# Two masked convolution layers on eight cores: another order of loads, steps and totals

### What does this kernel compute?

```python
# x: (1, 16, 2048, 2048) f32; weights: (16, 6, 11) per layer, depthwise
def conv(x, w):            # L0_conv and L1_conv
    m = tril(ones(2048, 2048))
    y = depthwise_conv(where(m, x, 0), w, padding=((5, 0), (5, 5)))
    return where(m, y, 0)

def gn(v, G=8, eps=1e-5):  # mean and variance over 2 channels and the whole plane
    return (v - mean) / sqrt(var + eps)

x = x + conv(gn(x), L0_conv_weight)
x = x + conv(gn(x), L1_conv_weight)
return x
```

### Which lines change?

The banded weights of layer 0 are loaded second instead of fifth. ScalarE sums the upper pieces 5, 7, 9 and 11 instead of 7, 9, 11 and 13 (VectorE has the others). The totals matmul of layer 0 stands ahead of the last three early chunks instead of the last two. The two outer tiles are the first two steps of layer 0; the chunks of layer 0 are split in the order (0,0), (1,0), then the rest of channel 0 and of channel 1. The totals matmul of layer 1 stands between the first halves of the two steps, with a semaphore of its own for its being read; the second of them leaves its last psum bank, where the totals lie, for last. PLAN0 has the same letters in another order.

```diff
--- before.py
+++ after.py
@@ -46,9 +46,9 @@
 COVER = (9, 10)
 EARLY = ([cq for cq in EARLY_LOADS if cq[1] not in COVER] + [(ch, q) for q in COVER for ch in range(CPG)])
 NE = len(EARLY)
-LATE = [(ch, q) for ch in range(CPG) for q in range(FE)]
+LATE = [(ch, 0) for ch in range(CPG)] + [(ch, q) for ch in range(CPG) for q in range(1, FE)]
 NP0 = len(LATE)
-STATS_BEFORE = 2
+STATS_BEFORE = 3
 
 UP_PIECES = 8
 UP_WORDS = (W - 1) * H // 2 // (UP_PIECES * P)
@@ -57,7 +57,7 @@
 NOUT = NBIG - CPG + 1
 UP_LAST = 2
 UPS_AFTER_LOWS = 8
-UPS_SUMMED = (7, 9, 11, 13)
+UPS_SUMMED = (5, 7, 9, 11)
 
 PE_US = 17 / 2400.0
 DMA_BYTES_PER_US = 315e3
@@ -159,10 +159,9 @@
         continue
     BN_UPTO[_item] = len(pieces_of(words_of(_item))) + max(BN_UPTO.values(), default=0)
 
-STEPS0 = [(0, q) for q in range(-1, FE)] + [(1, q) for q in range(-1, FE)]
+STEPS0 = [(ch, -1) for ch in range(CPG)] + [(ch, q) for ch in range(CPG) for q in range(FE)]
 NS0 = len(STEPS0)
 FORMS = list(EARLY)
-assert LATE == [(ch, q) for ch, q in STEPS0 if q >= 0]
 STEPS1 = [(ch, q) for ch in range(CPG) for q in range(FE)] + [(ch, q) for q in range(FE, NQ) for ch in range(CPG)]
 SPLITS = STEPS1[CPG * FE:]
 NS1 = len(STEPS1)
@@ -243,8 +242,8 @@
 
 
 PLAN0 = """
-    whxABlruhsrlyzohvcdilkhYZpplfhpfppgoglifffpphkglggohffilppphkgoglifffhkglggohppilffgogkippokikffgpgp
-    pfpgpoifpppgkfgofifgkgfogifgkofigkoik
+    whxBAlshrrlyzchuvrlohodppilikhkffpglgphfYZpgoliffppphkglgohffilfpphkgoglgiffppgkhogliffgkgpopiffgkgp
+    ppofipfpgkgfogppipfgkfogfifgkgofigkoik
     """.replace(" ", "").replace("\n", "")
 
 UPPER_FIRST, UPPER_B = 4, 8
@@ -465,6 +464,7 @@
         s_flo = sem("early_split")
         s_sums1 = sem("sums1_ready")
         s_tot1 = sem("total1_in_psum")
+        s_tot1_read = sem("total1_read")
         s_sqrt1_in = sem("sqrt1_wanted")
         s_sqrt1 = sem("sqrt1_done")
         s_fix1 = sem("fix1_ready")
@@ -480,6 +480,7 @@
         @block.sync
         def _(sp):
             sp.dma_start(c32[:, :], cst).then_inc(s_cst, 16)
+            sp.dma_start(bands[:, 0], w_bands[0]).then_inc(s_bands0, 16)
             sp.dma_start(c16[:, :], cst16).then_inc(s_cst16, 16)
 
             def load_low(cq):
@@ -500,8 +501,6 @@
                     load_low(which)
                 else:
                     load_up(which)
-                if n == 1:
-                    sp.dma_start(bands[:, 0], w_bands[0]).then_inc(s_bands0, 16)
                 if n == 5:
                     sp.dma_start(bands[:, 1], w_bands[1]).then_inc(s_bands1, 16)
 
@@ -682,7 +681,7 @@
                     act.wait_ge(s_kw1, 1)
                     act.wait_ge(s_strip, k + 1)
                     scale = ZSM[ch] if q < 0 else ZS[ch]
-                    slot = sums_slot(ch, k % (NS0 // CPG))
+                    slot = sums_slot(ch, q + 1)
                     A.activation(parts(ch, q)[0][:, :, PAD:], ps0(k), ACT.Identity, scale=scale,
                                  accum_out=slot(0)).then_inc(s_zhi, 1)
                     squares(ps0(k), scale, slot, 1 if q < 0 else TPC).then_inc(s_junk, 1)
@@ -939,7 +938,8 @@
             dve.wait_ge(s_junk, NS0 + NE)
             V.tensor_reduce(SUMS1, acc[:].rearrange("p a c n -> p (a c) n"), AX.X, ALU.add).then_inc(s_sums1, 1)
             dve.wait_ge(s_tot1, 1)
-            link(V.tensor_copy(TOT1, small_ps("stats1", 4)))
+            V.tensor_copy(TOT1, small_ps("stats1", 4)).then_inc(s_tot1_read, 1)
+            dve.wait_ge(s_tot1_read, 1)
             v1, v2 = [TOT1[:, ch:ch + 1] for ch in range(CPG)], [TOT1[:, CPG + ch:CPG + ch + 1] for ch in range(CPG)]
             V.scalar_tensor_tensor(MZ, v1[0], INV_SN, CONST1, ALU.mult, ALU.add)
             link(V.scalar_tensor_tensor(E2, v2[0], INV_S2N, CONST2, ALU.mult, ALU.add))
@@ -1126,7 +1126,11 @@
                 n = len(plan1(s, (1,)))
                 plans_ahead[s] = plan, n
                 seen = set()
-                for b, t, cnt, wt, src, p0, width, o in plan[:n]:
+
+                last_bank = plan[n - 1][0]
+                for b, t, cnt, wt, src, p0, width, o in sorted(plan[:n], key=lambda m: m[0] == last_bank):
+                    if s == AHEAD - 1 and b == last_bank and b not in seen:
+                        pe.wait_ge(s_tot1_read, 1)
                     T.matmul(ps1(s)[:, t:t + cnt, o:o + width], wt, src[:, :, p0:p0 + width], start=b not in seen, stop=False)
                     seen.add(b)
 
@@ -1143,11 +1147,13 @@
                 elif u[0] == "step0":
                     step0(u[1])
                 elif u[1] < AHEAD:
+                    if u[1] == AHEAD - 1:
+                        psum_free(u)
+                        pe.wait_ge(s_sums1, 1)
+                        T.matmul(small_ps("stats1", 4), ones[:, :], SUMS1, start=True, stop=True).then_inc(s_tot1, 1)
                     ahead(u[1])
                     if u[1] < AHEAD - 1:
                         continue
-                    pe.wait_ge(s_sums1, 1)
-                    T.matmul(small_ps("stats1", 4), ones[:, :], SUMS1, start=False, stop=False, skip_group_check=True).then_inc(s_tot1, 1)
                     for s in range(AHEAD):
                         if s == 0 or STEPS1[s][0] != STEPS1[s - 1][0]:
                             pe.wait_ge(s_w, 4 * CPG - CPG + STEPS1[s][0] + 1)
```

### What did one profiled run look like?

The page is one execution under the profiler, slowest core; times in us unless marked ns, Lnnn a source line. Parts: engine busy times, 40 slices in busy tenths (PEclk is TensorE's granted clock), DMA queues, the critical chain, the costliest instruction groups (busy, mean ns, idle before and its releaser), DMA issues.

```text
span 435.8 us, 6046 instructions; the slowest of 8 cores (432.3 to 435.8 us)
## 1 busy us (share of the span) xinstructions
PE 405.1 (93%) x2332; PEld 258.4 (59%) x2332; DVE 225.6 (52%) x459; ACT 196.7 (45%) x240; POOL 55.2 (13%) x178
## 2 busy tenths in 40 slices
PE   4999799999999499995999995999999999999997
PEld 2795547877656155662555642566555677865665
DVE  2178496757766979889466525654342321111110
ACT  2342653596826548986249621634322221111123
POOL 1220321111000051232420000100000000000001
PEclk9977989999999799995999998999999999999999
DMA  7999999998729945152994000399999992223232
GB/s 182 325 301 333 317 326 327 330 336 294 251 70 240 175 122 147 48 151 60 205 242 153 0 2 0 132 202 199 264 192 189 201 290 98 108 111 126 92 122 96
DMA packets 15804, 80.15 MB, mean 184 GB/s; under 512 B 1952, under 2 KB 4384, under 8 KB 15008
## 3 DMA queue, kind: packets, MB, share of 16 engines
q1 hardware_dynamic: 15776, 79.77, 65.3%
HBM read 61.94 MB, written 34.59 MB: 221 GB/s over the span
## 4 chain that ended last, share of the span: by engine, by line
PE 79%; DMA 8%; DVE 7%; ACT 2%; issue 2%; SPq 1%; POOL 0%; POOLq 0%; DVEq 0%; ACTq 0%
PE psum L1013 73%; DMA big<-xs 5%; PE psum L1158 3%; DMA store<-xl 3%; PE psum L1075 2%; DVE store L923 2%; PE psum L1130 1%; DVE store L934 1%; ACT store L635 1%; DVE big L903 1%; DVE store L903 1%; ACT big L666 0%; SPq L487 0%; ACT store L686 0%; ACT junk L656 0%
## 5 line engine op out<-in xcount | busy, mean ns | idle before, releaser
L1013 PE MATMUL psum<-store,wparts 128*128 128x384 f16 (+36 forms) x1512 | 215.6, 302 | 0.9 <-DVE big L923 0.7
L1013 PEld LDWEIGHTS psum<-store,wparts 128*128 128x128 f16 x1512 | 136.1, 97 | 77.7 <-issue 1.3
L1013 PE MATMUL psum<-store,bands 128*128 128x384 f32 (+23 forms) x384 | 117.9, 456 | 8.7 <-DMA bands<-wb 4.4
L1013 PEld LDWEIGHTS psum<-store,bands 128*128 128x128 f32 x384 | 71.9, 200 | 42.1 <-issue 19.2
L763 DVE BATCH_NORM_STATS2 bn<-store 128x6 f32<-128x512 f32 (+4 forms) x88 | 43.9, 564 | 23.5 <-POOL store L556 23.3
L710 ACT ACTIVATE big<-psum,sc 128x512 f32<-128x512 f32 (+13 forms) x21 | 17.4, 828 | 76.6 <-PE psum L1013 75.9
L1013 PE MATMUL psum<-big,wparts 128*128 128x504 f16 (+5 forms) x162 | 39.0, 393 | 11.5 <-DVE store L903 6.2
L983 DVE TENSOR_SCALAR big<-psum,sc 128x896 f32<-128x896 f32 (+11 forms) x16 | 15.4, 960 | 61.3 <-PE psum L1013 61.3
L635 ACT ACTIVATE store<-store,sc 128x128 f32<-128x128 f32 (+15 forms) x32 | 37.1, 1193 | 11.9 <-DMA store<-xl 8.4
L614 ACT ACTIVATE store<-psum 128x128 f32<-128x128 f32 (+10 forms) x22 | 17.6, 804 | 51.0 <-PE psum L1013 44.7
L763 DVE BATCH_NORM_STATS2 bn<-big 128x6 f32<-128x512 f32 (+1 forms) x48 | 29.5, 679 | 14.6 <-DMA big<-xu 14.6
(11 more groups left out here) (189 smaller groups left out, 274.6 us busy)
## 6 DMA issues: line engine op xcount, KB each, us to landing
big<-xu SPq DMA_DIRECT2D x16, 1023.5 KB, 22.8
out_u<-xu SPq DMA_DIRECT2D x16, 1023.5 KB, 17.4
store<-xl SPq DMA_DIRECT2D x2, 1032.0 KB, 19.4
store<-xl SPq DMA_DIRECT2D x2, 968.0 KB, 22.6
store<-xl SPq DMA_DIRECT2D x2, 904.0 KB, 26.3
out_l<-big SPq DMA_DIRECT2D x2, 896.0 KB, 14.8
store<-xl SPq DMA_DIRECT2D x2, 840.0 KB, 27.8
store<-xl SPq DMA_DIRECT2D x2, 776.0 KB, 27.5
```

The costliest lines, as they stand in the source:

```text
L1013: ins = T.matmul(out[:, t:t + cnt, o:o + width], wt, src[:, :, p0:p0 + width], start=b not in seen, stop=last_of[b] == n)
```

### How long did it take before?

| what | value |
|---|---|
| time, median of 3 runs | 438.97 us (438.62 to 439.28) |
| the profiled execution's own time | 437.61 us |
| its span (slowest core, core 6) | 435.8 us (cores 432.3 to 435.8) |
| TensorE (PE) busy | 405.1 us, 93% |
| VectorE (DVE) busy | 225.6 us, 52% |
| ScalarE (ACT) busy | 196.7 us, 45% |
| GpSimd (POOL) busy | 55.2 us, 13% |
| mean granted TensorE clock, core 6 | 0.961 |
| DMA, mean | 184 GB/s |
| chain that ended last | PE 79%, DMA 8%, DVE 7%, ACT 2%, issue 2% |

### Faster or slower?

Run time went down by 2.9%.

The changed kernel takes 425.81 us (median of 4 runs, 424.97 to 426.86) against 438.8 us before on the same chip; the ratio is 0.9705, 95% interval 0.9677 to 0.9733. The profiled execution took 425.2 us, with a span of 423.4 us on its slowest core, core 0 (435.8 us before, on core 6).

What follows compares the result with a forecast made beforehand. The prediction took TensorE, busy for 93% of the span, to bound the kernel. Its terms were 3 + 7.7 + 4 + 0.8 = 15.5 us, less 1.5 for new waits: 439 - 14 = 425 us, range 420 to 431.

Steps and rivals of the forecast that it cites:

- The totals of layer 0: At layer 0's totals matmul: one more chunk behind it brings TensorE there earlier; net gain about 3 us.
- the third split: Before layer 0's first wide step: a split put ahead of it adds some 3.3 us on VectorE.
- the moved chunk: Behind layer 0's totals matmul: 16 matmuls, about 5.8 us, so TensorE arrives at 126.0 us.
- The change of channel: Between layer 0's channels: 5.3 us of psum bank waits go and 2.4 us come from full clock; together 7.7.
- the allowance: 1.5 us taken off for new waits, as VectorE's mixing of early chunks hangs on transfers not moving with TensorE.
- The totals of layer 1: At layer 1's totals: second half step covers the 4.6 us wait, less 0.5; gain 4, plus 0.8 clock.
- The strongest way to a slower end: Third split and transfers delay every masked psum drain, eating all 15 us and 3 more: 442 us; chance 0.03 slower.

### Why the forecast time came out, and which terms were off

The measured gain was 13.0 us (ratio 0.9705) where 14 were forecast. Its main cause is the order of steps in layer 0 together with the place of the totals of layer 1: the kernel before with these two parts alone has a ratio of 0.9711 (0.9681 to 0.9741). The new order of steps alone gave 0.9846, about 6.8 us; with the totals of layer 1 put back behind both half steps, the changed kernel had 0.9815, so that this part is worth about 4.8 us (5.9 as the difference between the kernel with both parts and that with the order of steps alone). The other parts gave nothing: with two chunks instead of three behind the totals of layer 0 the ratio was 0.9692, with the old load order and the old pieces of ScalarE 0.967.

**The totals of layer 0: forecast about 3 us; nearly right in size, with another cause.** It was taken that TensorE comes to the totals matmul 5.8 us earlier, at 126.0, because a chunk is moved behind it, and waits for the sums until about 127; that the third split then adds 3.3 us to the chain up to the first wide step; and that the second outer tile (1.5 us) is done in the gap. Measured: the totals matmul ran at 127.41 instead of 131.71 us, 4.3 us earlier; from it to the first wide step it took 21.3 instead of 17.5 us, 3.8 us longer; so that step began 0.46 us earlier, with 1.44 us of outer tile done before it. (These are the slowest cores; in the mean of the eight cores it began 1.2 us later.) But TensorE was at the totals at 119.4 and waited 8.0 us:

```profile
127.41 0.56 PE L1146 MATMUL psum<-sc,ones 128*128 128x4 f32 x2 [8.04 <-DVE sc L796]
```

The forecast had not looked at the order in which the chunks are loaded and in which ScalarE prepares them, which follows the order of the chunks of layer 0. In the kernel before, the scaling of one early chunk stood behind ScalarE's copy of TensorE's last result, and TensorE waited for it:

```profile
54.86 6.71 PE L1013 MATMUL psum<-store,bands 128*128 128x512 f32 x12 [3.27 <-POOL store L556]
```

With the new order this wait is gone from all eight cores, and TensorE is at the totals 6.8 us earlier even with two chunks behind them (124.9 us). Either that or the moved chunk brings it there before the sums, and nothing is gained by both: from the sums on, a chain of ScalarE and VectorE (root, scales, three splits) sets the first wide step, which begins 21.0 to 21.3 us behind the totals matmul on every core with the new order and 17.5 us behind it on every core before. With two chunks behind the totals TensorE waited 2.0 us ahead of them and 5.7 us later, with three 8.0 and 1.3, and the first wide step began at 147.97 and 148.71. The step that failed is thus that the moved chunk brings the gain: in the whole change it brought none. Not counted here was the clock: the first 20 matmuls of the wide step took 4.19 instead of 6.45 us, a further gain of 2.26 us. The stop gave 0.46 + 1.44 + 2.26 = 4.2 us on the slowest cores, and by the same sum 2.8 us in the mean of the cores. So the terms that the forecast named gave 1.9 of its 3 us on the slowest cores, and the clock, which it had not counted here, filled the rest: that the size came out near is luck.

**The change of channel: forecast 7.7 us, less 1.5 for new waits; measured 2.6 (3.5 in the mean of the cores).** The two waits for a psum bank, 5.3 us together, did go, and the stretch from 192 to 206 us runs at a granted clock of 1.00 instead of 0.72. The same 20 matmuls behind the second wait took 6.92 us before and now take 4.18. What was mis-sized is the allowance. In the profiled execution two waits of 2.3 and 2.4 us came in, with a granted clock of 0.95 between 210 and 243 us:

```profile
215.38 9.05 PE L1013 MATMUL psum<-store,wparts 128*128 128x448 f16 x54 [2.34 <-DVE big L922]
226.84 13.09 PE L1013 MATMUL psum<-store,wparts 128*128 128x416 f16 x74 [2.41 <-DVE store L922]
```

VectorE works in its order, and the split that frees the bank stands behind a mixing that waited 4.3 us (the next one 3.7 us) for its xs transfer:

```profile
210.81 1.49 DVE L933 SCALAR_TENSOR_TENSOR store<-store,big 128x1280 f32<-128x1280 f32 x1 [4.33 <-DMA big<-xs]
...
212.88 2.35 DVE L922 SCALAR_TENSOR_TENSOR big<-psum,sc,big 128x2048 f16<-128x2048 f32 x1
```

The Trainium skill, Perfetto Trace Analysis, section Tensor Engine Instruction (MATMUL, LD_WEIGHTS), says of ScalarE, VectorE and GpSimd that they "are strict FIFO"; the rows agree, with the split at 212.88 behind the mixing that began at 210.81 and one scaling between them. The cause of the slow transfer is the copies of the upper triangle to the output, which share its queue and its DMA engines: with no such copy in layer 0 VectorE had no wait for xs, and the steps of layer 0 took 88.9 us instead of 95.7 (93.9 in the mean of the cores). The forecast had named just this hazard, at 1.5 us; by that run it was about 6.8 us on the slowest core, of which 4.75 are waits and the rest mostly a lower clock, and 5.0 us in the mean of the cores. The gain of this stop is then the 6.34 us by which layer 0 got shorter from its first wide step to the first half step of layer 1, less the 1.44 and 2.26 that belong to the first stop. How many of these waits appear differs: the kernel with the order of steps alone had one, of 2.8 us, and needed 94.4 us for layer 0.

**The totals of layer 1: forecast 4.8 us, measured 5.6 (6.0 in the mean of the cores).** With the totals matmul between the half steps the chain on VectorE runs beside the second of them. The stretch from the first half step to the second halves fell from 15.69 to 11.54 us. The rest of layer 1 fell from 168.93 to 167.48, by the clock: its first 12 matmuls took 4.15 us before and 2.69 after. TensorE now waits 1.26 us for the sums ahead of the totals matmul, in place of 0.79 us that it had waited for a psum bank between the half steps; the net 0.47 us is the 0.5 that was forecast. With the matmul put back the old wait returned whole:

```profile
257.64 5.18 PE L1158 MATMUL psum<-big,wparts 128*128 128x512 f16 x12 [4.55 <-DVE wparts L879]
```

and the 12 matmuls behind it took 5.18 us instead of 2.69.

**The clock.** Of the 12.4 us between the two spans 6.4 are busy time of TensorE for the same matmuls. Behind the two waits of 2.6 and 2.7 us at the change of channel the granted clock was 0.50 from 202.8 to 207 us, the lower of its two levels (1.2 of 2.4 GHz), and 20 matmuls took 6.92 us where they take 4.18 with no wait ahead. The Trainium skill, TensorE: Matmul & The Clock Gate, section What's actually happening, puts it as "the default state is throttled, and activity releases the throttle"; these rows agree. It is not so behind every wait: after the change the granted clock stayed at 1.00 behind the wait of 2.34 us, and fell to 0.61 (226.8 to 229 us) behind the one of 2.41 us that followed 9 us later. So a removed wait can be worth more than its length: 4.55 us of wait at the totals of layer 1, less 0.47 of new waiting, gave 5.6.

**The strongest way to a slower end** was that the third split and the transfers hold up every drain. The third split did lengthen the way from the totals matmul to the first wide step by 3.8 us, and the transfers did cost two waits; but seven of the nine wide steps behind the first began without a wait, so it stayed at a few microseconds. The end, 425.8 us, lies 0.8 us from the forecast because the misses went both ways: against 3, 6.2 (7.7 less the allowance) and 4.8 us, the three stops gave 4.2, 2.6 and 5.6 us on the slowest cores of the profiled executions, 12.4 for 14, and 2.8, 3.5 and 6.0 us in the mean of the cores.

### What carries over to other kernels?

Filler work moved behind a synchronization point helps only as far as it brings the engine there before its input is ready; beyond that it moves idle time from one side to the other, and only a shorter chain on the other engines helps. A narrow step between two wide ones with alternating buffers stops the pipeline at both ends; putting it ahead, where the engine waits anyway, removed 6 us of waits and the low clock after them, and brought up to 4.75 us of other waits. Background copies that look free can sit in front of a transfer which an in-order engine waits for, yet moving them to a stretch that has its own stores cost more (in the mean of the cores 13.4 us there for 5.0 us gained). A fixed order of chunks also fixes the order in which helper engines prepare them, so a change of it can open or close a stop far ahead of the place that was meant.

### What did the runs show that was not expected?

TensorE reached the totals of layer 0 earlier in every kernel with the new order of chunks, by 5.1 to 5.8 us in the mean of the cores beyond what a moved chunk gives, whether the load of the weights and the pieces of ScalarE were changed or not. A wait of 3.3 us at 51.6 us and the low clock behind it are the larger part of that. And in the run without the early copies the DMA engines were 91% busy in layer 1, at 197 GB/s. A store of 640 KB took 27 us to land, against 2.9 us in the changed kernel, and the output buffers came free too late, with waits of VectorE of up to 9.2 us.
